# VectorE's scans over tiles and its weighing, put in another order within a batch of a graph attention kernel

**Profile.** One profiled execution on the slowest core, in us unless ns is written; L12 is line 12 of the kernel. 1 busy time (PEld: TensorE's weight loads), 2 busy tenths in 40 slices (PEclk: granted clock), 3 DMA queues, 4 the chain that ended last, 5 costly groups with the idle time before them and its releaser, 6 DMA issues.

```text
span 5134.1 us, 107446 instructions
## 1 busy us (share of the span) xinstructions
PE 4439.8 (86%) x20495; PEld 3179.4 (62%) x20496; DVE 4095.6 (80%) x9797; ACT 2655.9 (52%) x7523; POOL 2812.5 (55%) x2932
## 2 busy tenths in 40 slices
PE   5979999999969899999999878899999999337998
PEld 3457767666744477676767644677677777224676
DVE  4569999999968699999999876799999999773344
ACT  0146666666633366666666523566666666452221
POOL 1157777777721377777777511777777777022111
PEclk9989999999989899999999989999999999657999
DMA  4468888888864588888888653888888888443221
GB/s 103 144 213 253 254 253 255 254 252 255 253 202 153 169 252 255 252 256 253 256 252 255 196 189 134 253 253 254 255 254 257 254 257 251 86 130 131 83 81 44
DMA packets 584586, 1079.09 MB, mean 210 GB/s; under 512 B 123639, under 2 KB 380467, under 8 KB 584496
## 3 DMA queue, kind: packets, MB, share of 16 engines
q0 software_dynamic: 241792, 788.38, 49.1%
q1 hardware_dynamic: 317856, 272.91, 17.7%
q10 hardware_dynamic: 24848, 16.88, 1.4%
HBM read 957.81 MB, written 124.42 MB: 211 GB/s over the span
## 4 chain that ended last, share of the span: by engine, by line
PE 30%; issue 24%; POOL 18%; DVE 17%; DMA 6%; DVEq 2%; ACT 1%; ACTq 1%; POOLq 0%; SPq 0%
POOL s_ring L828 18%; PE psQ L1076 11%; DVE s_W L1600 6%; PE psA L1160 5%; DMA s_ring<-kv_dram,s_idxb 4%; PE psQ L596 4%; PE psQ L1104 3%; PE psA L610 2%; PE psT L610 2%; DVE s_prod L1520 1%; PE psA L1076 1%; ACTq L877 1%; DVE s_prod L1526 1%; DVE s_M L1577 1%; DVE s_F L1575 1%
## 5 line engine op out<-in xcount | busy, mean ns | idle before, releaser
L828 POOL DMA_INDIRECT s_ring<-kv_dram,s_idxb x2640 | 2569.7, 973 | 930.1 <-issue 846.7
L1160 PE MATMUL psA<-s_W,s_G 128*128 128x272 f32 x5280 | 1419.7, 409 | 117.1 <-DVE psA L1613 110.4
L1104 PE MATMUL psQ<-s_qring,s_OH 128*128 128x264 f32 x5280 | 1426.8, 403 | 72.3 <-DVE s_prod L1526 46.2
L1160 PEld LDWEIGHTS psA<-s_W,s_G 128*128 128x128 f32 x5280 | 904.4, 191 | 350.3 <-issue 159.8
L1104 PEld LDWEIGHTS psQ<-s_qring,s_OH 128*128 128x128 f32 x5280 | 941.2, 193 | 285.3 <-issue 100.6
L1520 DVE TENSOR_TENSOR s_prod<-psQ,s_ring 128x1024 f32<-128x1024 f32 x660 | 804.7, 1219 | 261.6 <-DMA s_ring<-kv_dram,s_idxb 109.8
L1600 DVE TENSOR_TENSOR s_W<-s_ring,s_PP 128x256 f32<-128x256 f32 x2640 | 947.3, 421 | 33.9 <-PE psA L1160 11.9
L921 ACT ACTIVATE s_G<-s_iota_r,s_ndl 128x128 f32<-128x128 f32 x2640 | 866.3, 391 | 10.5 <-PE psA L1084 10.4
L1535 DVE TENSOR_REDUCE s_alpha<-s_prod 128x32 f32<-128x1056 f32 x660 | 827.0, 1253 | 23.5
L974 ACT ACTIVATE s_acc<-psA x1320 | 517.0, 392 | 547.2 <-PE psA L1147 526.0
L936 ACT ACTIVATE s_OH<-psG 128x512 f32<-128x512 f32 x660 | 394.5, 598 | 619.6 <-PE psG L1093 619.5
(11 more groups left out here) (258 smaller groups left out, 4269.8 us busy)
## 6 DMA issues: line engine op xcount, KB each, us to landing
s_qring<-qx_dram SPq DMA_DIRECT2D x1320, 132.0 KB
s_ring<-kv_dram,s_idxb POOLq DMA_INDIRECT x2640, 3.7
qx_dram<-s_ring POOLq DMA_DIRECT2D x75, 521.0 KB, 4.3
kv_dram<-s_ring POOLq DMA_DIRECT2D x75, 512.0 KB, 3.2
s_G<-qx_dram SPq DMA_DIRECT2D x75, 257.0 KB, 2.9
s_ring<-slots_dram SPq DMA_DIRECT2D x8, 2056.0 KB, 8.7
s_res<-res_dram SPq DMA_DIRECT2D x165, 64.5 KB
slots_dram<-s_zt ACTq DMA_DIRECT2D x8, 1032.0 KB, 15.0
```

The lines of the kernel that those rows point to most:

```text
L828: pool.indirect_dma_start(kv[:, an.r, t, :], None, kv_dram, bass.IndirectOffsetOnAxis(ap=idxb[:, an.r, t:t + 1], axis=0)).then_inc(kv_in[a ...
L1104: last = pe.matmul(psQ[:, j, 0:QW], OH[:, j, :], qring[:, 2 * x.i + h, :], start=True, stop=True)
L1160: last = pe.matmul(here, G[:, q.r, q.i * J + j, :], W[:, q.half, j, :, :].rearrange("p h w -> p (h w)"), start=False, stop=True, skip_grou ...
```

**Starting point.**

- time, median of 3: 5134.03 us (5130.13 to 5135.43)
- the profiled execution, its own time: 5135.87 us
- its span in the trace: 5134.1 us
- TensorE matmul busy: 4439.8 us (86%)
- VectorE busy: 4095.6 us (80%)
- GpSimd busy: 2812.5 us (55%)
- ScalarE busy: 2655.9 us (52%)
- VectorE, TensorE, GpSimd busy from 800 to 900 us (in an edge stage): 92.18, 92.68, 73.69 us
- DMA share and granted TensorE clock there: 0.82, 1.00

**Task.**

```python
kj = k[src] + e
vj = v[src] + e
alpha = jnp.einsum('ehd,ehd->eh', q[dst], kj) / jnp.sqrt(jnp.asarray(d, x.dtype))
m = jax.ops.segment_max(alpha, dst, num_segments=n)
...
ex = jnp.exp(alpha - m[dst])
denom = jax.ops.segment_sum(ex, dst, num_segments=n)
w = ex / (denom[dst] + EPS)
out = jax.ops.segment_sum(w[:, :, None] * vj, dst, num_segments=n)
```

**Modification.** In a batch's first group VectorE now runs `maxima_2` (scans over tiles) between the sum of the scores and the weighing; it ran at the start of the second group. In the second group `maxima_3` comes ahead of the product of the scores instead of behind it, and the sum of the scores (`reduce_scores`) comes after the weighing and the rescaling instead of ahead of them. On TensorE `maxima_up` (first group) and `subtract_maxima` (second group) move ahead of the second half of the older sums, and `factors` ahead of the second half of the queries' expansion. All instructions stay the same in number and shape.

```diff
@@ TensorE @@
                         add_up(old, 0, banks)
                         clear_other(old, 0, banks)
-                        add_up(old, 1, banks)
+                        if i == 0:
+                            maxima_up(batch(-1))
                         if i == 1:
                             subtract_maxima(batch(-1))
+                        add_up(old, 1, banks)
                         expand_q(quad(i + 1), 0)
-                        if i == 0:
-                            maxima_up(batch(-1))
                         if i == QB - 1:
                             turn_scores(batch(0))
                         clear_other(old, 1, banks)
+                        if i == 1:
+                            factors(batch(-1))
                         expand_q(quad(i + 1), 1)
                         if i == 0:
                             maxima_down(batch(-1))
-                        if i == 1:
-                            factors(batch(-1))
@@ VectorE @@
                     for i in range(QB):
                         if i == 1:
+                            maxima_3(batch(-1))
+                        scores(quad(i))
+                        edge_term(quad(i))
+                        if i != 1:
+                            reduce_scores(quad(i))
+                        if i == 0:
                             maxima_2(batch(-1))
-                        scores(quad(i))
-                        if i == 1:
-                            maxima_3(batch(-1))
-                        edge_term(quad(i))
-                        reduce_scores(quad(i))
                         if i == 1:
                             maxima_4(batch(-1))
                         weigh(quad(i - LQ))
                         if i == 1:
                             rescale(batch(-1))
+                            reduce_scores(quad(i))
                         if i == QB - 1:
                             maxima_1(batch(0))
```

**After the run.** Slower: a run takes 0.59% more time than it did.

The changed kernel takes 5167.78 us (5155.59 to 5171.88, 8 runs) against 5135.31 us of the kernel before beside it; the ratio is 1.0059, with a 95% interval of 1.0047 to 1.007. It is slower by 0.6%, where a gain of 1.9% was forecast. Its profiled execution spans 5159.8 us.

The account below looks back on a forecast made before the run. The prediction took a GpSimd-VectorE loop of 21.43 us a batch as the bound, then the gathers. A gain of at most 138 us less 42 us of new waits gave 96 us, so 5038 us, range 5000 to 5095.

Parts of the forecast that it names:

- a loop of 21.4 us: GpSimd and VectorE, edge stages: second group's weighing, eight gathers, product; 21.43 us a batch, cut to about 18.7 us.
- a possible loss: Waits for TensorE's expanded queries, named only as an alternative to the other new waits costing over 0.84 us a batch.
- What would come next: After the loop the gathers bind: 2569.7 us busy plus 792 us between them, against 930.1 us of GpSimd idle time.
- all new waits: TensorE waiting for VectorE's scans, VectorE for rescaling factors: 0.25 us a batch, 42 us in all.
- the prediction's ceiling: The most that can be gained before the gathers bind, 138 us.
- the way to the other side: New waits on TensorE and VectorE exceed the 138 us gain and make the kernel slower; chance of slower 0.07.
- strongest counter case: New waits cost over 0.84 us a batch; at 1.1 us, 182 us in all, about 5178 us; slower had 0.07.
- the prediction's own sum: Whole kernel: gain of at most 138 us less the new waits, put at 42 us, leaves 96 us.

**Why the prediction was wrong.**

**What limited the kernel before, and that the change takes it away: right in the main.** The prediction read a loop of 21.4 us in the trace: GpSimd waits once a batch for the weighing in the second group, gathers eight tiles, and the product of the second group waits for them. In the changed kernel GpSimd's gap ahead of a batch's first gather falls from 0.84 to 0.33 us on average (first edge stage), its idle time from 930.1 to 839.4 us, and VectorE's idle time ahead of the products from 261.6 to 173.2 us. The loop was not all that the products waited for, though: their wait for TensorE's expanded queries, which the prediction names only as a possible loss, was 90.8 us before (168 times) and is 15.3 us in the changed kernel, while the wait for rows falls from 109.8 to 84.8 us. How much of the gain that is possible comes from each is not shown.

**What would come next: the failed step.** The prediction put all new waits at 0.25 us a batch, 42 us in all, and took the gathers' busy time, 2569.7 us, as fixed. Both were wrong: the new wait is 146.7 us, and the gathers are busy 127 us longer. These two are the main cause of the slower time: the change puts two new limits in the place of the old loop, each of them about as long as that loop.

1. *The exponentials come late.* VectorE waits 146.7 us for them ahead of the second factor, the product of the exponentials with the edge weights (161 times, up to 1.0 us), where the kernel before has 2.6 us. The prediction saw that TensorE now subtracts the maxima between the two halves of the older sums, and looked for the price in TensorE's wait for the maxima and in VectorE's wait for the rescaling factors. The first is 50.3 us in all ahead of TensorE's weight loads (30.8 us before), the second 2.2 us; the larger price lies one engine further. ScalarE builds the second half of its selection matrices ahead of the exponentials, and that needs the second half of those sums, which now come after the subtraction. So the subtraction is early (done at 1019.69 us in the batch that was read) and its result lies there until 1021.34 us, though ScalarE was free for it from 1020.31 us. With the exponentials moved ahead of that half of the selection the wait is 0.5 us in all.

2. *One gather a batch is held.* In the first group the weighing now comes behind the scans over tiles, and in the first edge stage 51 of the 53 gathers that begin within this weighing are held: they take over 1.3 us, up to 2.2 us, and end 0.82 to 0.83 us after it; within the other weighings none takes over 1.21 us. The gathers' busy time grows by 127 us (2569.7 to 2696.7 us), 0.77 us a batch, and that is taken from an engine that has hardly any other gap left: 16 gathers at their mean of 1.02 us and 16 gaps of 0.30 us are 21.1 us of a batch of 21.35 us (with the mean before, 0.97 us, they would be 20.4 us). With the weighing ahead of the scans and of the sum the busy time is 2574.9 us, and no gather in the first stage takes over 1.3 us.

**The two limits lie side by side, so that neither alone shows its price.** With only the late exponentials taken away the kernel took 5170.18 us (ratio to the kernel before 1.0052, 1.0033 to 1.0071): VectorE's wait of 146.7 us went, and its wait for gathered rows rose from 84.8 to 274.0 us; GpSimd, with no gap over 0.32 us between two gathers from 500 to 1400 us, sets the pace there, and in that same run a batch with a gather over 1.5 us takes 21.60 us and one without a held gather 20.69 us. With only the held gather taken away, by weighing ahead of the scans, it took 5140.58 us (1.0008, 0.9998 to 1.0017), with a wait for the exponentials of 143.4 us; VectorE sets the pace there: from 500 to 1400 us it waits only 0.7 us for rows, and GpSimd's idle time is back at 938.5 us. With both taken away it took 5021.77 us (0.9769, 0.9753 to 0.9786). So with the two new limits gone the rest of the change gains what the prediction's ceiling allows: 138 us was its limit, from GpSimd's idle time beyond the 0.30 us gaps, and 115 us came (5137.09 us of the kernel before beside that run less 5021.77).

**Of the way to the other side, half was seen.** The prediction's strongest counter case had new waits of over 0.84 us a batch eat up the 138 us, with 5178 us at 1.1 us a batch. The wait for the exponentials alone is 0.89 us (146.7 us in 165 batches), and the time 5167.78 us. That the two times are so near is partly luck: by the prediction's own sum 147 us of waits would make the kernel 9 us slower, which is about what it took with the held gather taken away (5140.58 against 5137.09 us); the rest of the loss comes with the held gather, which the prediction does not have. A slower kernel had a chance of 0.07, because the new position of TensorE's subtraction had been read against its own inputs, not against the order of ScalarE's program, which the diff does not touch.

**What the hold is.** The weighing is four products that each read two tensors in SBUF, the ring and the factors, and the gather reads its indices there. The Trainium skill, "SBUF — State Buffer", section "Who interferes with whom", says that a VectorE instruction with two SBUF inputs contends with a GpSimd instruction that reads SBUF; by the section "SBUF: two separate sides" of the same page, the one that starts first has the shared ports for the whole instruction. The traces agree with it in ordinary weighings: in the changed kernel all 161 gathers that begin within the second group's weighing end 0.81 to 0.84 us after the end of one of its four products, 159 of them after that of the first or the second. In the first group's weighing 155 of 158 end that long after the last product, so the hold measured there lasts over all four products, 1.40 us, not over one of 0.4 us. There the measurement decides.

Why the four products hold as one was not settled. In every order tried in which the first group's weighing comes behind the scans over tiles, the gathers that begin in it wait for its end (the earlier they begin, the longer); in both orders in which it comes ahead of them, and in the kernel before, none is held. A sum between the scans and the weighing did not end the hold (53 held gathers in the first stage), nor did a sum behind the weighing (51 of 53). But scans ahead in the group are not the whole condition: the second group's weighing comes behind other scans in the changed kernel, and in the kernel before behind the scans over tiles as well, with the product of the scores between, and none of the 161 and 155 gathers that begin in it takes over 1.21 us. Nor was it tested which instruction of the step does it, one of its two scans or the copy or the addition ahead of them.

**What to carry to other kernels.**

When an instruction is moved ahead on one engine, read what its consumer's engine has in front of it in program order, also where the diff leaves that engine alone: an early result gains nothing while its reader stands behind something that the move has made later. When one limit has been taken away and the time stays, look at which wait has grown (here the rows of the gathers, 84.8 to 274.0 us) and take the next limit away together with the first, since two limits of one length hide each other. An instruction's duration on one engine is not a constant under a new order on another: compare the busy time of unchanged instructions before and after.

**What was not expected of the hardware.**

- A gather's record stretches from 0.95 to as much as 2.4 us where it begins within the first group's weighing (four products of VectorE with two inputs in SBUF), or just ahead of it, behind the scans over tiles; there it ends 0.82 to 0.84 us after the last product. Those four products then take 1.40 to 1.41 us on average, against 1.42 to 1.46 us for the other weighings, which let gathers in between the products.
- Where the gathers begin decides how long one is held: with the exponentials first 29 of 53 batches in the first stage had a gather over 1.3 us, with TensorE's subtraction put back 28 of 53, though in all three stages 138 of the 141 and 158 of the 159 gathers that begin in that weighing end about 0.82 us after its last product. So such a kernel's batches take two different times (21.60 and 20.69 us with the exponentials first), and its time moves with changes that do not touch the gathers.
